# Loads of group 3 ahead of the bias wait, and another order of casts, masks and adds in the first groups

## The chip, the cores and the metric

The kernel runs on one core of a Trainium2 chip. The metric is the device time in microseconds (us) of one execution. The core has four compute engines that the text names as the profile does: PE (matrix multiply; PEld is its weight load), DVE (vector), ACT (scalar, with activation functions) and POOL (GpSimd); SP issues the DMAs. Each engine runs its own instructions strictly in the order in which they are written, and waits on semaphores where the code says so.

## The reference

For each of 128 samples x is a 64 x 256 array, u and v are the same 256 x 16 array of that sample, and W (256 x 256) and a bias are shared:

```python
z1 = einsum('bfi,bir->bfr', x, v) / 256
z  = einsum('bfr,bor->bfo', z1, u) / 16
y  = einsum('bfi,oi->bfo', x, W) + fc_bias + z + cond
return x + gelu(y)                       # exact gelu
```

## The kernel before, in words

The 128 samples are handled in G = 16 groups of 8. One group is 512 columns (8 samples of 64 rows) on 128 partitions, twice, since the 256 inputs are two chunks of 128 (chunk 0 and chunk 1). The input of a group is packed in one array of 896 KB: x0 and x1 (256 KB each), v (128 KB) and u (256 KB).

Each product is taken in split precision. A value is cast to a rounded high part (`x_hi`, `v_hl` first half, `u_hi`, `z1_hl`), and a subtraction gives the low part (`x_lo`, `v_hl` second half, `u_lo_bias`, `z1_rest`). Casts are on ACT, the low parts of x on DVE (in group 2 and 3 that of chunk 1 is on POOL, `split_x_last`), those of v and u on POOL.

For a group g the work runs so:

- ACT casts x, v and u when they have landed: `split_x(g)` (L287 by chunks for g under 4, L298 for a whole group after that), `split_v(g)` (L282), `split_u(g)` (L305).
- DVE takes the low part of x: `split_x_chunk` (L369) or `split_x` (L375). POOL takes the low parts of v (L233) and of u (L238).
- PE forms z1 in `ranks(g)` (L489), and x times W in `main(g)` (L498).
- DVE multiplies z1 with a block mask, `mask_z1(g)` (L390). ACT then rounds it twice, `round_z1(g)` (L311, L313), DVE takes the rest in `split_z1(g)` (L396, L399).
- PE adds the low-rank part and the bias in `finish(g)` (L538, L543). The bias enters as rows of `u_lo_bias`, which SP copies there with two small DMAs of 8 KB, `load_bias_rows(g)` (L159), from `bias_hl`, which DVE computes once (L425, L430, L433; `bias_lo_ready`).
- ACT applies gelu to the finished bank, `gelu(g)` (L318), DVE adds x in `add_residual(g)` (L380), and SP stores the group (L164).

The order is written out by hand, one list for each engine. PE's list runs `main` of groups 0 to 2 with `ranks` of groups 0 and 1 between them, then `finish(0)`, `ranks(2)`, `finish(1)`, `ranks(3)`, `main(3)`, `finish(2)`, and from group 4 on `ranks(g)`, `main(g)`, `finish(g - 1)`. From group 4 on DVE repeats `split_x(g + 1)`, `mask_z1(g)`, `add_residual(g - 2)`, `split_z1(g)`, and ACT repeats `split_x(g + 1)`, `split_v(g + 1)`, `gelu(g - 2)`, `split_u(g)`, `round_z1(g)`. This repeated part is called the loop below. What stands before it, for groups 0 to 3, is called the head.

Groups 0 to 3 are loaded in pieces (`load_piece`, L150), later ones whole (`load(g)`, L154). SP keeps LOOKAHEAD = 5 groups in flight: in its loop it issues `load(g + 5)`, waits for `finish(g)` to copy the bias rows of group g + 3, and then waits for `add_residual(g)` to store group g. All DMAs go through the one queue of SP. Buffers: two for `x_hi`, `x_lo`, `v_hl` and the banks of z1 (`pz`), three for `u_hi`, `u_lo_bias`, `z1_hl`, `z1_sel` and the banks of y (`py`), and none is reused for the raw input. On POOL `split_v(g)` from group 4 on (but the last) also waits for the low part of x of the same group.

Of the kernel before, what the change touches and what calls it, by code (L numbers as in the profile page):

```python
# [33 lines left out]
def low_rank_layer(nc, packed, wT, cond_fc_bias, out):  # L34
    with ExitStack() as ctx:
# [51 lines left out]
        bias_lo_ready = sem("bias_lo_ready")  # L87
# [58 lines left out]
        @block.sync  # L146
        def _(sp):
            def load_piece(g, piece):
                at, n = PIECES[piece]
                sp.dma_start(raw[:, g * IN_LEN + at:g * IN_LEN + at + n],  # L150
                             packed[g, :, at:at + n]).then_inc(early[g][piece], 16)

            def load(g):
                sp.dma_start(raw[:, g * IN_LEN:(g + 1) * IN_LEN], packed[g]).then_inc(landed[g], 16)  # L154

            def load_bias_rows(g):
                for half in range(2):
                    at = QR + half * QB
                    sp.dma_start(f32(flat(u_lo_bias[g % UBUFS][at:at + QB, :, :])),  # L159
                                 f32(bias_hl[QB * g:QB * (g + 1), half, :])).then_inc(bias_rows[g % UBUFS], 16)  # L160

            def store(g):
                sp.wait_ge(added, g + 1)
                sp.dma_start(out[g], x_of(g)).then_inc(stored, 16)  # L164

            for c in range(C):
                load_piece(0, f"x{c}")
                sp.dma_start(w_raw[:, c, :], wT[:, c, :]).then_inc(w_landed[c], 16)  # L168
            load_piece(0, "v")
            sp.dma_start(cond_fc[:, :], cond_fc_bias).then_inc(cond_landed, 16)  # L170
            for g in (1, 2):
                for piece in ("x0", "x1", "v"):
                    load_piece(g, piece)
            for g in range(2):
                load_piece(g, "u")
            sp.wait_ge(bias_lo_ready, 1)
            load_bias_rows(0)
            for piece in ("x0", "x1", "v"):
                load_piece(3, piece)
            load_bias_rows(1)  # L180
            for g in (2, 3):
                load_piece(g, "u")
            load_bias_rows(2)
            for g in range(EARLY, LOOKAHEAD):
                load(g)

            for g in range(G - 2):
                if EARLY <= g + LOOKAHEAD < G:
                    load(g + LOOKAHEAD)
                if g + UBUFS < G:  # L190
                    sp.wait_ge(y_done, g + 1)
                    load_bias_rows(g + UBUFS)
                store(g)

            for o in range(C):
                cols = slice(o * N, (o + 1) * N)
                sp.wait_ge(chunk_added, o + 1)
                sp.dma_start(out[G - 2, :, cols], x_of(G - 2)[:, cols]).then_inc(part_stored, 16)
            for n, (q, o) in enumerate(LAST_PARTS):
                cols = last_cols(q, o)  # L200
                sp.wait_ge(part_added, n + 1)
                sp.dma_start(out[LAST, :, cols], x_of(LAST)[:, cols]).then_inc(part_stored, 16)
            sp.wait_ge(stored, 16 * (G - 2))
            sp.wait_ge(part_stored, 16 * (C + len(LAST_PARTS)))

        @block.gpsimd
        def _(pool):
# [28 lines left out]
            def split_u(g):  # L236
                pool.wait_ge(u_hi_ready, g + 1)
                nc.gpsimd.tensor_tensor(flat(u_lo_bias[g % UBUFS][0:QR, :, :]), u_of(g)[0:QR, :],  # L238
                                        flat(f32(u_hi[g % UBUFS][0:QR, :, :])), ALU.subtract).then_inc(u_lo_ready, 1)

            def split_x_last(g):
                pool.wait_ge(x_hi_ready, x_hi_count(g, 1))
                nc.gpsimd.tensor_tensor(x_lo[g % 2][:, 1, :], x_of(g)[:, N:2 * N],
                                        f32(x_hi[g % 2][:, 1, :]), ALU.subtract).then_inc(x_lo_last_ready, 1)
# [7 lines left out]
            split_x_last(2)  # L252
            split_v(2)
            split_u(0)
            split_x_last(3)
            split_v(3)
            split_u(1)
            split_v(4)
            split_u(2)
            split_u(3)  # L260
            for g in range(4, LAST):
                split_v(g + 1)
# [4 lines left out]
        def _(act):  # L267
# [47 lines left out]
            def gelu(g):  # L315
                act.wait_ge(y_done, g + 1)
                y = py[g % YBUFS][:, :, :]
                nc.scalar.activation(y, y, ACT.Gelu).then_inc(gelu_done, 1)  # L318
# [8 lines left out]
            split_v(2)  # L327
            round_z1(0)
            split_u(0)
            split_x(3)  # L330
            split_v(3)
            round_z1(1)
            split_u(1)
            gelu(0)
            round_z1(2)
            split_x(4)
            split_v(4)
            gelu(1)
            split_u(2)
            round_z1(3)  # L340
            split_u(3)
            for g in range(4, LAST - 1):
                split_x(g + 1)
                split_v(g + 1)
# [18 lines left out]
        def _(dve):  # L363
# [76 lines left out]
            mask_z1(1)  # L440
            split_x_chunk(3, 0)
            split_z1(1)
            add_residual(0)
            mask_z1(2)
            split_x(4)
            split_z1(2)
            add_residual(1)
# [194 lines left out]
```

## Time and profile before

| what | value |
|---|---|
| median of 3 runs | 92.83 us (92.76 to 92.91) |
| the profiled execution's own time | 92.97 us |
| span of its instructions | 91.3 us |
| PE busy | 80.3 us (88%) |
| DVE busy | 76.1 us (83%) |
| ACT busy | 65.7 us (72%) |
| POOL busy | 40.0 us (44%) |
| granted PE clock, mean | 0.989 of full speed |
| DMA moved | 23.89 MB, 262 GB/s over the span |

Starts are microseconds from the first instruction of the span. The profiled execution's own time is longer than the span by 1.67 us, which lie outside the instructions. Busy times overlap one another, and consecutive instructions of one engine overlap by about 0.1 us, so the distance from start to start says more than a duration. A bracket at a row's end gives the time for which the engine was idle before it and what ended that.

### The profile page before, as it was taken

The numbers are of one execution on the slowest core, as the hardware profiler recorded it, in microseconds if no ns is written. First come the engines' busy times: TensorE is split into PE (matmuls) and PEld (weight loads), VectorE is DVE, ScalarE is ACT, GpSimd is POOL, SyncE is SP. The second block draws the span as 40 slices with busy tenths as digits, with TensorE's granted clock in tenths as the row PEclk, the third lists the DMA queues.
The fourth block names the chain that finished last, engine by engine and source line by source line (L and its number), as shares of the span: only waits on it lengthen the run. The fifth ranks groups of instructions, "written<-read, shape, count | busy, mean of one in ns | idle before, by whom it ended". The sixth has DMA issues, their size and how long they took to land.

```text
span 91.3 us, 1439 instructions
## 1 busy us (share of the span) xinstructions
PE 80.3 (88%) x473; PEld 68.9 (76%) x473; DVE 76.1 (83%) x96; ACT 65.7 (72%) x106; POOL 40.0 (44%) x47
## 2 busy tenths in 40 slices
PE   5869999989479959999999999999999999799810
PEld 3437678978268758989898989898989896799800
DVE  3675999770896699999999999999999999969920
ACT  6144976928809979797979797979797979739410
POOL 5436496940351480808080808080808086650000
PEclk9999999999999999999999999999999999999995
DMA  1799938889989909898999898989898606050594
GB/s 28 257 253 336 376 93 266 251 352 333 337 368 300 351 28 290 341 292 329 296 356 294 343 311 347 292 325 288 323 324 329 265 27 237 0 230 4 198 364 139
DMA packets 7545, 23.89 MB, mean 262 GB/s; under 512 B 945, under 2 KB 2225, under 8 KB 7537
## 3 DMA queue, kind: packets, MB, share of 16 engines
q1 hardware_dynamic: 7536, 23.79, 74.8%
q8 instruction: 4, 0.07, 0.3%
q14 instruction: 5, 0.03, 0.1%
HBM read 15.14 MB, written 8.39 MB: 258 GB/s over the span
## 4 chain that ended last, share of the span: by engine, by line
DVE 64%; DMA 10%; SPq 9%; ACT 6%; issue 4%; PE 2%; ACTq 0%
DVE x_lo L375 16%; DVE raw L380 16%; DVE pz L390 10%; DVE z_rest L396 9%; DVE z_hl L399 9%; DMA cond_fc<-cond_fc_bias 5%; DMA raw<-packed 5%; SPq L159 4%; SPq L150 4%; ACT x_hi L298 2%; PE py L498 2%; ACT z_hl L311 1%; DVE bias L425 1%; ACT py L318 1%; SPq L168 1%
## 5 line engine op out<-in xcount | busy, mean ns | idle before, releaser
L233 POOL TENSOR_TENSOR v_hl<-raw,v_hl 128x256 fp32r<-128x256 f32 x16 | 13.6, 850 | 32.4 <-DVE x_lo L375 29.3
L498 PE MATMUL py<-x_hi,w_hi 128*128 128x512 f32 (+1 forms) x68 | 25.1, 384 | 1.4 <-ACT w_hi L273 1.1
L498 PE MATMUL py<-x_lo,w_hi 128*128 128x512 f32 (+1 forms) x68 | 25.0, 383 | 0.1
L498 PE MATMUL py<-x_hi,w_lo 128*128 128x512 f32 (+1 forms) x68 | 24.7, 378 | 0.0
L238 POOL TENSOR_TENSOR u_lo_bias<-raw,u_hi 64x512 fp32r<-64x512 f32 x16 | 20.6, 1289 | 4.0 <-ACT u_hi L305 4.0
L311 ACT CAST z_hl<-pz 64x512 fp32r<-64x512 f32 x16 | 9.3, 581 | 13.5 <-DVE pz L390 13.5
L489 PE MATMUL pz<-x_hi,v_hl 128*128 128x256 f32 x64 | 16.2, 286 | 1.8 <-POOL v_hl L233 1.8
L380 DVE TENSOR_TENSOR raw<-py,raw 128x1024 f32<-128x1024 f32 x14 | 17.0, 1217 | 0.9 <-ACT py L318 0.7
L375 DVE TENSOR_TENSOR x_lo<-raw,x_hi 128x1024 fp32r<-128x1024 f32 x12 | 14.9, 1246 | 3.3 <-ACT x_hi L298 3.0
L489 PE MATMUL pz<-x_lo,v_hl 128*128 128x256 f32 x64 | 16.0, 283 | 0.0
L498 PEld LDWEIGHTS py<-x_hi,w_hi 128*128 128x128 f32 x68 | 12.6, 189 | 4.1 <-ACT x_hi L287 1.1
L318 ACT ACTIVATE py<-py 128x1024 f32<-128x1024 f32 x15 | 14.9, 999 | 0.0
L498 PEld LDWEIGHTS py<-x_hi,w_lo 128*128 128x128 f32 x68 | 12.7, 188 | 2.6 <-POOL w_lo L248 0.2
L498 PEld LDWEIGHTS py<-x_lo,w_hi 128*128 128x128 f32 x68 | 12.7, 189 | 2.5 <-DVE x_lo L369 0.8
L489 PEld LDWEIGHTS pz<-x_hi,v_hl 128*128 128x128 f32 x64 | 12.2, 191 | 2.8 <-issue 1.7
L396 DVE TENSOR_TENSOR z_rest<-pz,z_hl 64x512 f32<-64x512 f32 x16 | 10.9, 684 | 2.3 <-ACT z_hl L311 1.9
L298 ACT CAST x_hi<-raw 128x1024 fp32r<-128x1024 f32 x12 | 12.5, 1044 | 0.0
L538 PE MATMUL py<-z_hl,u_hi 128*128 128x256 f32 x64 | 10.7, 284 | 1.9 <-DVE z_hl L399 1.9
L489 PEld LDWEIGHTS pz<-x_lo,v_hl 128*128 128x128 f32 x64 | 12.3, 192 | 0.0
L538 PEld LDWEIGHTS py<-z_hl,u_hi 128*128 128x128 f32 x64 | 9.6, 189 | 3.2 <-DVE z_hl L399 2.3
L399 DVE TENSOR_TENSOR z_hl<-z_rest,pz 64x512 fp32r<-64x512 f32 x16 | 11.1, 692 | 0.6
L390 DVE TENSOR_TENSOR pz<-pz,mask 128x512 f32<-128x512 f32 x16 | 11.1, 697 | 0.4
(37 smaller groups left out, 78.0 us busy)
## 6 DMA issues: line engine op xcount, KB each, us to landing
raw<-packed SPq DMA_DIRECT2D x12, 896.0 KB, 7.0
outT<-raw SPq DMA_DIRECT2D x14, 512.0 KB, 3.9
raw<-packed SPq DMA_DIRECT2D x12, 256.0 KB, 4.1
raw<-packed SPq DMA_DIRECT2D x4, 128.0 KB, 4.5
u_lo_bias<-bias_hl SPq DMA_DIRECT2D x32, 8.0 KB
outT<-raw SPq DMA_DIRECT2D x2, 256.0 KB, 3.0
outT<-raw SPq DMA_DIRECT2D x4, 128.0 KB, 2.6
w_raw<-wT SPq DMA_DIRECT2D x2, 128.0 KB, 3.4
```

Of the source, the lines that this page charges most:

```text
L233: nc.gpsimd.tensor_tensor(v_hl[g % 2][:, :, 1, :], v_of(g).rearrange("p (a r) -> p a r", r=QR), f32(v_hl[g % 2][:, :, 0, :]), ALU.subtract ...
L238: nc.gpsimd.tensor_tensor(flat(u_lo_bias[g % UBUFS][0:QR, :, :]), u_of(g)[0:QR, :], flat(f32(u_hi[g % UBUFS][0:QR, :, :])), ALU.subtract). ...
L298: nc.scalar.copy(flat(x_hi[g % 2][:, :, :]), x_of(g)).then_inc(x_hi_ready, C)
L318: nc.scalar.activation(y, y, ACT.Gelu).then_inc(gelu_done, 1)
L375: nc.vector.tensor_tensor(flat(x_lo[g % 2][:, :, :]), x_of(g), flat(f32(x_hi[g % 2][:, :, :])), ALU.subtract).then_inc(x_lo_ready[1], 1)
L380: nc.vector.tensor_tensor(x_of(g), flat(py[g % YBUFS][:, :, :]), x_of(g), ALU.add).then_inc(added, 1)
L390: nc.vector.tensor_tensor(pz[g % 2][:, :], pz[g % 2][:, :], mask[:, :, :, :].rearrange("p q b f -> p (q b f)"), ALU.mult).then_inc(z1_mask ...
L396: nc.vector.tensor_tensor(z1_rest[g % 2][QR:P, :], pz[g % 2][0:QR, :], f32(z1_hl[g % ZBUFS][0:QR, :]), ALU.subtract).then_inc(z1_rest_read ...
L399: nc.vector.tensor_tensor(z1_hl[g % ZBUFS][QR:P, :], z1_rest[g % 2][QR:P, :], pz[g % 2][QR:P, :], ALU.add).then_inc(z1_split, 1)
L489: last = nc.tensor.matmul(pz[s][:, cols], v_hl[s][:, c * NQ + q, :, :].rearrange("p a r -> p (a r)"), x[s][:, c, cols], start=n == 1, stop ...
L498: return nc.tensor.matmul(y, w[:, c, o * P:(o + 1) * P], x[g % 2][:, c, cols], start=(c, n) == (0, 0), stop=False, skip_group_check=True)
L538: return nc.tensor.matmul(y, u_hi[g % UBUFS][:, q, o * P:(o + 1) * P], z1_hl[g % ZBUFS][:, q * QN:(q + 1) * QN], start=False, stop=False, ...
```

## The change

Three lists are reordered; no instruction is added or removed. On SP the three pieces x0, x1 and v of group 3 go ahead of the wait for the bias, the bias rows of groups 0 and 1 follow that wait together, and the load of group 4 goes ahead of the bias rows of group 2. On POOL the low parts of u of groups 1 and 2 are each one place earlier. On ACT the casts of u of groups 1, 2 and 3 are earlier, and the casts of x and v of group 4 stand ahead of the rounding of z1 of group 2. On DVE the mask of group 2 stands ahead of the addition of group 0.

```diff
@@ SP
             for g in range(2):
                 load_piece(g, "u")
-            sp.wait_ge(bias_lo_ready, 1)
-            load_bias_rows(0)
             for piece in ("x0", "x1", "v"):
                 load_piece(3, piece)
-            load_bias_rows(1)
+            sp.wait_ge(bias_lo_ready, 1)
+            for g in range(2):
+                load_bias_rows(g)
             for g in (2, 3):
                 load_piece(g, "u")
-            load_bias_rows(2)
             for g in range(EARLY, LOOKAHEAD):
                 load(g)
+            load_bias_rows(2)
@@ POOL
             split_u(0)
+            split_u(1)
             split_x_last(3)
             split_v(3)
-            split_u(1)
+            split_u(2)
             split_v(4)
-            split_u(2)
             split_u(3)
@@ ACT
             split_u(0)
+            split_u(1)
             split_x(3)
             split_v(3)
             round_z1(1)
-            split_u(1)
+            split_u(2)
             gelu(0)
-            round_z1(2)
             split_x(4)
             split_v(4)
+            round_z1(2)
             gelu(1)
-            split_u(2)
+            split_u(3)
             round_z1(3)
-            split_u(3)
@@ DVE
             split_z1(1)
+            mask_z1(2)
             add_residual(0)
-            mask_z1(2)
             split_x(4)
```

## Rows read from the trace of the kernel before

**Rows 1.** The page: transfer rate in 40 slices of the span, and the chain's shares.

```profile
GB/s 28 257 253 336 376 93 266 251 352 333 337 368 300 351 28 290 341 292 329 296 356 294 343 311 347 292 325 288 323 324 329 265 27 237 0 230 4 198 364 139
...
DVE 64%; DMA 10%; SPq 9%; ACT 6%; issue 4%; PE 2%; ACTq 0%
```

**Rows 2.** Timeline of DVE in the loop: start, duration, line, tiles.

```profile
30.31 1.47 DVE L375 TENSOR_TENSOR x_lo<-raw,x_hi 128x1024 fp32r<-128x1024 f32 x1 [0.72 <-ACT x_hi L298]
31.81 0.70 DVE L390 TENSOR_TENSOR pz<-pz,mask 128x512 f32<-128x512 f32 x1
...
33.66 0.68 DVE L396 TENSOR_TENSOR z_rest<-pz,z_hl 64x512 f32<-64x512 f32 x1
...
35.11 1.23 DVE L375 TENSOR_TENSOR x_lo<-raw,x_hi 128x1024 fp32r<-128x1024 f32 x1
```

**Rows 3.** Timeline of DVE in the head.

```profile
12.18 1.17 DVE L369 TENSOR_TENSOR x_lo<-raw,x_hi 128x512 fp32r<-128x512 f32 x1
...
14.82 0.70 DVE L390 TENSOR_TENSOR pz<-pz,mask 128x512 f32<-128x512 f32 x1
15.55 0.69 DVE L369 TENSOR_TENSOR x_lo<-raw,x_hi 128x512 fp32r<-128x512 f32 x1
...
23.01 1.23 DVE L375 TENSOR_TENSOR x_lo<-raw,x_hi 128x1024 fp32r<-128x1024 f32 x1 [2.25 <-ACT x_hi L298]
```

**Rows 4.** The chain that ended last, in order of time: start, us, what.

```profile
16.84 4.64 DMA raw<-packed
```

**Rows 5.** Timeline of ACT, head and first turn of the loop.

```profile
13.43 0.62 ACT L305 CAST u_hi<-raw 128x512 fp32r<-128x512 f32 x1
14.79 1.24 ACT L287 CAST x_hi<-raw 128x512 fp32r<-128x512 f32 x2 [0.74 <-DMA raw<-packed]
...
17.89 1.00 ACT L318 ACTIVATE py<-py 128x1024 f32<-128x1024 f32 x1
...
27.57 0.58 ACT L311 CAST z_hl<-pz 64x512 fp32r<-64x512 f32 x1 [2.84 <-DVE pz L390]
...
28.71 0.61 ACT L305 CAST u_hi<-raw 128x512 fp32r<-128x512 f32 x1
29.23 1.05 ACT L298 CAST x_hi<-raw 128x1024 fp32r<-128x1024 f32 x1
...
33.68 1.05 ACT L298 CAST x_hi<-raw 128x1024 fp32r<-128x1024 f32 x1
```

**Rows 6.** Timeline of SP: start and time of issue.

```profile
10.53 1.35 SPq L159 DMA_DIRECT2D u_lo_bias<-bias_hl  x2
...
14.62 0.92 SPq L150 DMA_DIRECT2D raw<-packed  x2
15.57 1.23 SPq L159 DMA_DIRECT2D u_lo_bias<-bias_hl  x2
```

**Rows 7.** DMA issues near 7.0, 15.1 and 20.6 us: count, KB, us to landing.

```profile
raw<-packed SPq DMA_DIRECT2D x2, 256.0 KB, 5.1
...
raw<-packed SPq DMA_DIRECT2D x1, 256.0 KB, 3.0
...
raw<-packed SPq DMA_DIRECT2D x1, 896.0 KB, 9.3
```

**Rows 8.** Timeline of POOL.

```profile
11.51 1.29 POOL L243 TENSOR_TENSOR x_lo<-raw,x_hi 128x512 fp32r<-128x512 f32 x1 [0.41 <-ACT x_hi L287]
...
14.12 1.29 POOL L238 TENSOR_TENSOR u_lo_bias<-raw,u_hi 64x512 fp32r<-64x512 f32 x1 [0.17 <-ACT u_hi L305]
...
17.36 0.74 POOL L233 TENSOR_TENSOR v_hl<-raw,v_hl 128x256 fp32r<-128x256 f32 x1
...
29.40 1.29 POOL L238 TENSOR_TENSOR u_lo_bias<-raw,u_hi 64x512 fp32r<-64x512 f32 x1 [3.07 <-ACT u_hi L305]
```

**Rows 9.** Timeline of PE: finish(0)'s last matmuls and the last one of ranks(2).

```profile
16.91 0.64 PE L543 MATMUL py<-z_sel,u_lo_bias 72*128 72x256 f32 x4
...
18.23 0.28 PE L489 MATMUL pz<-x_lo,v_hl 128*128 128x256 f32 x1
```

## The prediction

> **What bounds the kernel now.** I read the chain of waits first, then the timelines of DVE, ACT, POOL and SP, then the DMA issues with their landings. The chain is DVE for 64% of the span [rows 1]. In the loop DVE has no idle row: its instructions follow one another start to start. The low part of x takes 1.23 us of each turn [rows 2], mask and add together 1.85 us (31.81 to 33.66), the two steps of split_z1 1.45 us (33.66 to 35.11): about 4.55 us a turn. The change touches nothing there. So the question is when the loop starts, which is the low part of x of group 5 at 30.31 us [rows 2], and whether what is won by then survives to the end.
>
> Before that start DVE stands idle, and two of those waits are long and on the path. It waits 2.25 us until 23.01 for the cast of group 4 [rows 3], which waits for the load of group 4: issued at 16.84, landed 4.64 us later, at 21.48 [rows 4]. And it waits 0.72 us at 30.31 for the cast of group 5, which stands on ACT behind the cast of u of group 3 (28.71 to 29.23) [rows 2, 5].
>
> **The load of group 4.** SP's queue starts again at 10.53, when the bias is ready [rows 6]. With the change two pairs of bias rows come first: 1.35 and 1.23 us, with 0.04 us after each, so 10.53 + 1.39 + 1.27 = 13.19. Two loads of u take 0.95 us (14.62 to 15.57) [rows 6]. So the load of group 4 is issued at 14.14 instead of 16.84, 2.70 us earlier: three issues of group 3 (about 1.43 us, at half of 0.95 each) have moved to before 10.53, where SP only waited, and the bias rows of group 2 (1.27 us) behind it. With the same 4.64 us it lands at 18.8. It may lie behind u of groups 2 and 3: issued at about 13.2 and 13.7, and landing 3.0 us later as before [rows 7], at 16.7; 0.92 MB more at the 352 GB/s of slice 9, where it moved before [rows 1], are 2.6 us, so 19.3. Above that the bound is the old 21.48, since no byte has been put ahead of it. I take 18.8 to 19.3.
>
> **DVE until the low part of group 4.** Nothing changes before mask_z1(1) at 14.82 [rows 3]. ACT casts u of group 0 at 13.43 and, 0.52 us later (the distance 28.71 to 29.23), u of group 1: 13.95, ended 14.56 [rows 5]. Then x of group 3 starts at 14.47, not 14.79. Its pieces queue behind u of group 1, which was issued at about 7.2 and landed 5.1 us later, at 12.3 [rows 7]; x0, x1 and v (0.66 MB at the 376 GB/s of slice 5 [rows 1]) take 1.7 us more, so the last lands at 14.1, in time.
>
> POOL now takes the low part of u of group 1 right after that of group 0: 14.12 + 1.29 = 15.4 to 16.7 [rows 8]. DVE starts the low part of x of group 3, chunk 0, at 15.55 [rows 3], in the middle of it. The trace shows what that does. Chunk 0 of group 2 started at 12.18 under a POOL subtraction that ended at 12.80, and lasted until 13.35: 1.17 us instead of 0.69, ending 0.55 us after POOL [rows 3, 8]. The same shows at 30.31: 1.47 us, where POOL worked until 30.69 [rows 2, 8]. So I let it end at 16.66 + 0.55 = 17.21 instead of 16.24; POOL's next, x_lo of chunk 1, then waits in turn, until 17.2 + 1.15 = 18.35. The Trainium skill, page "SBUF — State Buffer", section "Who interferes with whom", says that a DVE instruction with two SBUF inputs and a GpSimd instruction that reads SBUF exclude each other, the second being blocked fully until the first ends. Taken literally, with no part of the blocked one overlapping, chunk 0 would need its 0.69 us from 16.66 on, and the sum below would be 3.11 us instead of 3.25 us; the row at 12.18 shows the smaller addition, so I keep that.
>
> Then DVE goes on: split_z1(1) 17.22 (its rounding on ACT, 0.32 us earlier than before like the cast of x ahead of it, is long done) plus 1.45 = 18.67. The mask of group 2 needs ranks(2), which ended at 18.23 + 0.28 = 18.51 [rows 9] and depends on nothing that moves; so mask(2) starts at 18.67, add(0) follows, and both are through after 1.85 us, at 20.52. Gelu(0) is ready for the add: ACT starts it at 17.6, after finish(0) (16.91 + 0.64 = 17.55) [rows 9], and 1.00 us later [rows 5] it is 18.6, against an add at about 19.3. ACT then has nothing before x of group 4 but its landing: at 18.8 to 19.3 it starts, and 1.08 us later (29.23 to 30.31 [rows 2, 5]) DVE could go, at 19.9 to 20.4. So DVE itself sets the time: x_lo of group 4 at **20.52 instead of 23.01, 2.49 us earlier**. A landing up to 19.4 costs nothing. POOL is through by then: 18.35, v of group 3 0.7 us [rows 8], u of group 2 1.29 us: 20.3. That cover is only 0.2 us thick.
>
> **From group 4 to the loop.** From 23.01 to the rounding of group 3 on ACT at 27.57 the trace has 4.56 us of DVE work without a gap [rows 3, 5], and the inputs (rounding of group 2 at about 20.4, gelu(1) at about 21.6 to 22.7) come in time in the new order too. So the rounding of group 3 starts at 25.08. The instruction after its two casts starts 1.14 us later (27.57 to 28.71 [rows 5]); that was the cast of u and is now the cast of x of group 5, which saves **0.52 us**. 26.22 plus 1.08 gives x_lo of group 5 at 27.30, instead of 30.31: 3.01 us. Cast of u of group 3 goes before the rounding, where ACT waits for the mask anyway (2.84 us of idle time before [rows 5]); without that cover it would cost its 0.52 us again. POOL's low part of u of group 3 moves with it, from 29.40 to about 23.5, and is gone when DVE starts: x_lo of group 5 takes 1.23 us instead of 1.47 [rows 2]. That is **0.24 us** more. 2.49 + 0.52 + 0.24 is **3.25 us** at mask(4). The moved loads of group 3 by themselves give nothing on DVE's path: cast 0.32 us earlier, x_lo waits for POOL. Their worth is that the queue behind them is shorter.
>
> **The sum.** 92.97 - 3.25 = 89.72 us for the profiled execution. It stood 0.14 above the median 92.83, so 89.58; I say 89.6. After mask(4) every list is the old one and moves as a whole.
>
> **Rivals.**
> 1. *Load of group 4 late.* It still shares a queue that was about full. Each microsecond after 19.4 costs one: landing at 21.48 gives 2.1 us, 91.7. Against it: 2.70 us earlier issue with fewer bytes ahead.
> 2. *DVE and POOL collide once more.* If POOL is 0.2 us later than worked out, the low part of u of group 2 meets x_lo of group 4; the price reaches 1.1 us, 90.7.
> 3. *Loads of the loop fall behind,* and the start won is given back. Load 6 is issued after add(0), at about 20.9, 0.3 us later than before, and needed at 33.68 - 3.25 = 30.4 [rows 5]. With its old 9.3 us [rows 7] it lands at 30.2. It was slow for the load of group 5 ahead of it, which now moves earlier, so I give this little; but with 3 us more of delay all is lost and the time is 92.8, no change. Slice 15, at 28 GB/s [rows 1], shows that the queue had run empty before the loop's rhythm set in.
> 4. *Slower: bias rows behind the loads.* The rows of group 0 are issued at 10.53 as before, but 0.66 MB now stand ahead. finish(0) needs them at 16.91 [rows 9]. The trace has no landing for them. If the queue keeps order they land soon after 14.1 and cost nothing; if they took as long as the slowest load, 9.3 us [rows 7], after their second issue at 11.3, finish(0) would go on at 20.6, 3.7 us late, and all behind it too (ranks(2), then mask(2), which has 0.16 us to spare): the time is 89.6 + 3.5 = 93.1. It decides from a landing at about 20.3 on. The Trainium skill, page "DMA: Bandwidth & Descriptors", section "Queues, rings and completion order", says that a DMA engine takes descriptors in the order of the ring: by that rule the rows do wait behind the loads of group 3, and no longer than those take.
>
> **How the numbers follow.** The forecast has 0.62 (its own range 89.2 to 90.1, from 0.14 and 0.3 us on the lock and the landing). Rival 1 has 0.12, rival 2 0.08, rival 3 0.07, rival 4 0.07; 0.04 stay for less collision than I count, below 89.2. The range 89.0 to 91.2 takes in the forecast, rival 2, that rest and half of rival 1. Within 0.2% (0.19 us) of the median is about what a measurement of this kernel can tell from no change. Forecast, rivals 1 and 2, the rest, and a part of rival 3 are faster: 0.89. The other part of rival 3 is no change: 0.04. Rival 4 is slower: 0.07.
>
> **What would show it.** In the profile after: load of group 4 issued near 14.1 and landed before 19.4; the low part of x of group 3 lasting about 1.65 us; x_lo of group 4 near 20.5 with no wait of 2 us; x_lo of group 5 near 27.3, 1.23 us long; then 4.55 us turns without idle time. It is wrong if finish(0) waits after 17, if ACT waits for group 4 beyond 19.4, or if a cast in the loop waits for its load.

## The result: 0.8 us instead of the 3.2 us forecast

The changed kernel takes **91.98 us** (median of 4 runs, 91.84 to 92.10), the kernel before 92.81 us beside it: a ratio of 0.9895, with the 95% interval 0.9871 to 0.9919. It is faster, but by 0.83 us, and 89.6 us with its range up to 91.2 missed it. The profiled execution took 92.1 us, its span is 90.4 us.

The chain of waits of the changed kernel, read as in [rows 1] and [rows 4]: first the transfer rate in 40 slices and the shares from the page, then three pieces of the chain in order of time (start, us, what).

```profile
GB/s 32 249 257 310 382 354 137 315 223 376 296 292 330 344 112 317 330 306 310 283 336 365 279 317 300 353 286 319 325 328 334 267 27 239 0 239 4 199 363 137
...
DVE 64%; DMA 14%; SPq 6%; ACT 6%; issue 3%; PE 2%; ACTq 0%
```

```profile
14.68 7.05 DMA raw<-packed
21.83 1.05 ACT x_hi L298
22.91 1.23 DVE x_lo L375
```

The load of group 4 was issued 2.16 us earlier than in [rows 4] (16.84), but it took 7.05 us instead of 4.64. It landed at 21.73, against 21.48 before. The DMA share of the chain rose from 10% to 14%: the wait at SP became a longer transfer. Slice 9 (18.1 to 20.3 us; a slice is 90.4 / 40 = 2.26 us) moved 223 GB/s, where slice 9 of [rows 1] has 352.

The timeline of DVE, where [rows 2] and [rows 3] have the old one:

```profile
14.38 0.70 DVE L390 TENSOR_TENSOR pz<-pz,mask 128x512 f32<-128x512 f32 x1
15.15 3.87 DVE L369 TENSOR_TENSOR x_lo<-raw,x_hi 128x512 fp32r<-128x512 f32 x1
...
20.50 0.70 DVE L390 TENSOR_TENSOR pz<-pz,mask 128x512 f32<-128x512 f32 x1
21.23 1.22 DVE L380 TENSOR_TENSOR raw<-py,raw 128x1024 f32<-128x1024 f32 x1
22.91 1.23 DVE L375 TENSOR_TENSOR x_lo<-raw,x_hi 128x1024 fp32r<-128x1024 f32 x1 [0.46 <-ACT x_hi L298]
...
29.69 1.23 DVE L375 TENSOR_TENSOR x_lo<-raw,x_hi 128x1024 fp32r<-128x1024 f32 x1 [0.19 <-ACT x_hi L298]
30.95 0.70 DVE L390 TENSOR_TENSOR pz<-pz,mask 128x512 f32<-128x512 f32 x1
...
34.24 1.23 DVE L375 TENSOR_TENSOR x_lo<-raw,x_hi 128x1024 fp32r<-128x1024 f32 x1
```

Two things happened ahead of 22.91. The low part of x of group 3, chunk 0, took 3.87 us where 0.69 stood in [rows 3]. And the low part of x of group 4 waited another 0.46 us for its cast. So it started at 22.91, only 0.10 us earlier than the 23.01 of [rows 3]. From there to the low part of group 5 it is 6.78 us (22.91 to 29.69); that is the forecast's distance (20.52 to 27.30), against 7.30 before. The loop's turn is 4.55 us (29.69 to 34.24), as before. At mask(4) the gain is 31.81 - 30.95 = 0.86 us: 0.10 from the start of group 4, 0.52 from the cast of u of group 3, 0.24 from the low part of group 5 without POOL beside it.

POOL, ACT and SP over the same stretch, in this order, one timeline each, in the places of [rows 8], [rows 5] and [rows 6]:

```profile
14.68 2.55 POOL L238 TENSOR_TENSOR u_lo_bias<-raw,u_hi 64x512 fp32r<-64x512 f32 x2
17.18 1.30 POOL L243 TENSOR_TENSOR x_lo<-raw,x_hi 128x512 fp32r<-128x512 f32 x1
18.43 1.18 POOL L233 TENSOR_TENSOR v_hl<-raw,v_hl 128x256 fp32r<-128x256 f32 x1
```

```profile
17.78 1.01 ACT L318 ACTIVATE py<-py 128x1024 f32<-128x1024 f32 x1 [0.18 <-PE py L543]
21.83 1.04 ACT L298 CAST x_hi<-raw 128x1024 fp32r<-128x1024 f32 x1 [3.04 <-DMA raw<-packed]
```

```profile
11.08 2.60 SPq L159 DMA_DIRECT2D u_lo_bias<-bias_hl  x4
13.73 0.91 SPq L150 DMA_DIRECT2D raw<-packed  x2
14.68 0.43 SPq L154 DMA_DIRECT2D raw<-packed  x1
15.16 1.23 SPq L159 DMA_DIRECT2D u_lo_bias<-bias_hl  x2
```

POOL worked without a gap from 14.68 on: two low parts of u, then chunk 1 of x. DVE's instruction, started at 15.15, ended at 19.02, which is 0.54 us after chunk 1 ended on POOL (17.18 + 1.30 = 18.48). It was let in behind the third POOL instruction, not the first; the next one, the low part of v, then stretched to 1.18 us in its turn. ACT waited 3.04 us for the load of group 4 after it had finished gelu(0).

So the prediction met two waits side by side: a late load and a collision with POOL. With the load alone in time, DVE would have been ready at 22.45 (21.23 + 1.22); with the collision alone gone, the load's landing at 21.73 would still have held it. The experiments take them apart.

### The profile page after: what moved, and what is told of

Read it like the earlier page. It is cut to its first block, busy times and chain, and to the rows that moved or that the text cites. A ratio compares the mean times of both kernels' runs of the same rounds, so it can differ in the third digit from the quotient of the medians.

```text
span 90.4 us, 1439 instructions
## 1 busy us (share of the span) xinstructions
PE 81.9 (91%) x473; PEld 71.3 (79%) x473; DVE 77.7 (86%) x96; ACT 65.5 (72%) x106; POOL 40.9 (45%) x47
## 4 chain that ended last, share of the span: by engine, by line
DVE 64%; DMA 14%; SPq 6%; ACT 6%; issue 3%; PE 2%; ACTq 0%
DVE raw L380 16%; DVE x_lo L375 16%; DVE pz L390 10%; DVE z_rest L396 9%; DVE z_hl L399 9%; DMA raw<-packed 8%; DMA cond_fc<-cond_fc_bias 6%; SPq L159 3%; SPq L150 2%; ACT x_hi L298 2%; PE py L498 2%; ACT z_hl L311 1%; ACT py L318 1%; SPq L168 1%; DVE bias L425 1%
## 5 line engine op out<-in xcount | busy, mean ns | idle before, releaser
L233 POOL TENSOR_TENSOR v_hl<-raw,v_hl 128x256 fp32r<-128x256 f32 x16 | 14.1, 881 | 33.7 <-DVE x_lo L375 30.4
L498 PE MATMUL py<-x_hi,w_hi 128*128 128x512 f32 (+1 forms) x68 | 25.6, 392 | 0.7 <-ACT w_hi L273 0.5
L238 POOL TENSOR_TENSOR u_lo_bias<-raw,u_hi 64x512 fp32r<-64x512 f32 x16 | 20.6, 1292 | 1.6 <-ACT u_hi L305 1.6
L489 PE MATMUL pz<-x_hi,v_hl 128*128 128x256 f32 x64 | 16.8, 293 | 0.5 <-POOL v_hl L233 0.5
L489 PE MATMUL pz<-x_lo,v_hl 128*128 128x256 f32 x64 | 16.5, 289 | 0.0
L489 PEld LDWEIGHTS pz<-x_hi,v_hl 128*128 128x128 f32 x64 | 12.8, 200 | 1.2 <-DVE x_lo L375 0.9
L489 PEld LDWEIGHTS pz<-x_lo,v_hl 128*128 128x128 f32 x64 | 12.8, 200 | 0.0
L538 PEld LDWEIGHTS py<-z_hl,u_hi 128*128 128x128 f32 x64 | 10.1, 197 | 3.0 <-DVE z_hl L399 2.0
```

What stands on the lines that cost most here:

```text
L233: nc.gpsimd.tensor_tensor(v_hl[g % 2][:, :, 1, :], v_of(g).rearrange("p (a r) -> p a r", r=QR), f32(v_hl[g % 2][:, :, 0, :]), ALU.subtract ...
L489: last = nc.tensor.matmul(pz[s][:, cols], v_hl[s][:, c * NQ + q, :, :].rearrange("p a r -> p (a r)"), x[s][:, c, cols], start=n == 1, stop ...
L498: return nc.tensor.matmul(y, w[:, c, o * P:(o + 1) * P], x[g % 2][:, c, cols], start=(c, n) == (0, 0), stop=False, skip_group_check=True)
L538: return nc.tensor.matmul(y, u_hi[g % UBUFS][:, q, o * P:(o + 1) * P], z1_hl[g % ZBUFS][:, q * QN:(q + 1) * QN], start=False, stop=False, ...
```

## The experiments

The kernels of each of the four groups below ran on one chip, with runs of the kernel before beside them (medians 93.47, 93.78, 93.12 and 93.54 us in the four groups), so ratios are compared, not microseconds. "Group 4" below is the start of the low part of x of group 4 on DVE. The distance from mask_z1(1) to it takes out a head that starts a little earlier or later; the forecast's was 20.52 - 14.82 = 5.70 us.

### The parts alone

**The changed kernel again**, with no edit, on this chip:

> The changed kernel, profiled once more. Theory 'steady': the late landing of the load of group 4 (issued 14.68, 7.05 us) comes from the new order of the queues and engines and shows again, at 6.5 to 7.5 us; x_lo of group 4 again near 22.9; time 91.8 to 92.1. Theory 'chance': the transfers vary from one execution to the next; the load takes 4.6 to 6 us this time, and x_lo of group 4 starts where DVE lets it, near 22.4. Both theories: x_lo of group 3, chunk 0, on DVE takes 3 to 4 us under three POOL instructions in a row.

Measured: 92.19 us, ratio 0.984 [0.9749, 0.9932]. The load was issued at 14.04 and took 6.9 us, chunk 0 took 2.92 us, group 4 started at 22.13. Both waits are there again, each a little smaller.

**POOL's old list**, all else as in the change:

```diff
             split_u(0)
-            split_u(1)
             split_x_last(3)
             split_v(3)
-            split_u(2)
+            split_u(1)
             split_v(4)
+            split_u(2)
             split_u(3)
```

> The changed kernel with the POOL list of the kernel before. Theory 'lock chain': POOL's instructions in a row held DVE; with the old list, chunk 0 of group 3 on DVE meets at most u of group 0 and perhaps x_lo of chunk 1, so it takes 0.7 to 1.7 us and not 3.87, and the second half of z1 of group 1 is ready near 18 instead of 20.47. If the load of group 4 was late for its own reasons ('load'), the time stays at 91.7 to 92.0, as the cast of group 4 waits for it all the same; if it was late because DVE and POOL blocked each other, it lands in about 4.6 us, x_lo of group 4 starts near 20.7 and the time is 89.6 to 90.2.

Measured: 91.94 us, ratio 0.9819 [0.9735, 0.9902], no different from the change itself. Its DVE timeline and its chain:

```profile
14.29 0.70 DVE L390 TENSOR_TENSOR pz<-pz,mask 128x512 f32<-128x512 f32 x1
15.06 1.05 DVE L369 TENSOR_TENSOR x_lo<-raw,x_hi 128x512 fp32r<-128x512 f32 x1
...
23.08 1.23 DVE L375 TENSOR_TENSOR x_lo<-raw,x_hi 128x1024 fp32r<-128x1024 f32 x1 [2.67 <-ACT x_hi L298]
```

```profile
14.28 7.62 DMA raw<-packed
```

Chunk 0 is back at 1.05 us, so POOL's row of instructions was what stretched it. But nothing is won: DVE now waits 2.67 us for the load, which took 7.62 us. The load's delay is therefore not a consequence of the collision.

**SP's old list**, all else as in the change:

```diff
+            sp.wait_ge(bias_lo_ready, 1)
+            load_bias_rows(0)
             for piece in ("x0", "x1", "v"):
                 load_piece(3, piece)
-            sp.wait_ge(bias_lo_ready, 1)
-            for g in range(2):
-                load_bias_rows(g)
+            load_bias_rows(1)
             for g in (2, 3):
                 load_piece(g, "u")
+            load_bias_rows(2)
             for g in range(EARLY, LOOKAHEAD):
                 load(g)
-            load_bias_rows(2)
```

> The changed kernel with the SP list of the kernel before, so that the load of group 4 is issued near 16.8 instead of 14.7. Theory 'load': it takes 4.6 us again, lands near 21.5 as in the other two, and the time is 91.8 to 92.1: the earlier issue was worth nothing. Theory 'lock chain': the time is the same too, since DVE is held until about 22.4; x_lo of group 3, chunk 0, lasts 3 to 4 us here as well. A rival, that the earlier issue was what won the 0.8 us, gives 92.6 to 92.9.

Measured: 92.55 us, ratio 0.9877 [0.9835, 0.992]. The gain stays without SP's part. The forecast of 4.6 us for the load was missed: in the profiled execution (93.44 us, above that median) it was issued at 16.46, behind a pair of rows as in the kernel before, and took 6.6 us. Chunk 0 took 3.80 us.

**SP's new list alone**, on the kernel before:

```diff
-            sp.wait_ge(bias_lo_ready, 1)
-            load_bias_rows(0)
             for piece in ("x0", "x1", "v"):
                 load_piece(3, piece)
-            load_bias_rows(1)
+            sp.wait_ge(bias_lo_ready, 1)
+            for g in range(2):
+                load_bias_rows(g)
             for g in (2, 3):
                 load_piece(g, "u")
-            load_bias_rows(2)
             for g in range(EARLY, LOOKAHEAD):
                 load(g)
+            load_bias_rows(2)
```

> The kernel before with only the SP list of the changed one. Here no chain of POOL instructions meets DVE. If the order of the transfers makes the load of group 4 slow, it takes 6.5 to 7.5 us again; if the blocking of DVE and POOL made it slow, it takes 4.6 to 5 us and lands near 19 to 19.5. In both cases the old lists of ACT and DVE (rounding of group 2 first, the cast of u of group 3 in the way) leave x_lo of group 4 near 22.5 to 23.0 and the time at 92.3 to 92.9.

Measured: 93.3 us, ratio 0.9994 [0.9954, 1.0033]: no change. The load was issued at 14.18 and took 7.4 us. It landed at 21.6, no earlier than before, and chunk 0 took 2.87 us beside POOL. So issuing it 2.7 us earlier brought nothing with ACT, DVE and POOL in their old order (group 4 started at 23.51). The low part of group 5 lasted 1.46 us after 0.72 us of idle time, as in [rows 2]: the 0.52 and 0.24 us belong to the other lists.

### What makes the load late

All four have POOL's old list, so that the collision doesn't hide the load. Only the order on SP's queue differs.

**The bias rows of group 3 out of the way** of the transfer (they are issued at 17.8 in the changed kernel, while it runs):

```diff
                     load(g + LOOKAHEAD)
+                if g == 0:
+                    store(0)
                 if g + UBUFS < G:
                     sp.wait_ge(y_done, g + 1)
                     load_bias_rows(g + UBUFS)
-                store(g)
+                if g > 0:
+                    store(g)
```

> The changed kernel with the old POOL list, as the run with that list, in which DVE waited 2.67 us for group 4, whose load took 7.65 us; now the bias rows of group 3 are issued behind the store of group 0 (near 21) and not at 17.5, in the middle of that load. Theory 'small copies': issuing those two small copies stalls the load in flight; without them it takes 4.6 to 5.2 us, lands at 18.9 to 19.5, x_lo of group 4 starts near 20.4 to 20.7 and the time is 89.4 to 90.0. Theory 'rate': the transfers as a whole deliver no faster here; the load still takes 7 to 7.7 us, x_lo of group 4 starts near 23 and the time stays at 91.3 to 92.3.

Measured: 92.02 us, ratio 0.9823 [0.9745, 0.9901]; the load was issued at 14.06 and took 7.3 us. Those rows are not the cause.

**u of groups 2 and 3 ahead of the wait for the bias**, so that their pieces follow those of group 3 without a pause:

```diff
                 load_piece(3, piece)
+            for g in (2, 3):
+                load_piece(g, "u")
             sp.wait_ge(bias_lo_ready, 1)
             for g in range(2):
                 load_bias_rows(g)
-            for g in (2, 3):
-                load_piece(g, "u")
```

> The changed kernel with the old POOL list and, besides, the loads of u of groups 2 and 3 ahead of the bias wait too, so that the load of group 4 is issued near 13.2 and the queue does not run empty. Theory 'small copies': it is through, or nearly so, before the rows of group 3 are issued near 17.5, lands at 18 to 18.7, and the time is 89.4 to 90.0. Theory 'rate': the load lands at 21 to 22 whatever its issue, and the time stays at 91.3 to 92.3.

Measured: 90.76 us, ratio 0.967 [0.9581, 0.9759]. The DMA issue view near 13.86 (count, KB, us to landing):

```profile
raw<-packed SPq DMA_DIRECT2D x1, 896.0 KB, 4.9
```

Issued 0.8 us earlier than in the change, the load took 4.9 us. The pieces of u were still moving: issued at 9.32 and 9.81, they landed at 15.6 and 16.3 (the view of issues near 9.6, median of the two):

```profile
raw<-packed SPq DMA_DIRECT2D x2, 256.0 KB, 6.4
```

The second landed 2.4 us after the issue of the load; in the change it was 2.5 us (17.2 against 14.68). So a load is not slow for the mere reason that pieces ahead of it still move when it is issued. Chunk 0 took 3.31 us here, although POOL's list is the old one: POOL's instructions happened to follow one another without a gap (starts at 14.82, 16.06, 17.32); the load landed at 18.8 and group 4 started at 21.95, set by the collision.

**The bias rows of group 2 ahead of the load of group 4:**

```diff
                 load_piece(g, "u")
+            load_bias_rows(2)
             for g in range(EARLY, LOOKAHEAD):
                 load(g)
-            load_bias_rows(2)
```

> The changed kernel with the old POOL list and the bias rows of group 2 ahead of the load of group 4 again, which is issued near 15.6, with the load of group 5 right behind it. If rows between the two loads held the load of group 4, it now takes 4.6 to 5.2 us, lands at 20.2 to 20.8 and the time is 90.5 to 91.1. Theory 'small copies' of group 3, issued near 17.5 in the middle of it: 6 to 7 us, landing near 22, time 91.3 to 92.3. Theory 'rate': landing 21.5 to 22 as well.

Measured: 90.62 us, ratio 0.967 [0.959, 0.975]. The chain has the load so:

```profile
15.20 4.67 DMA raw<-packed
```

It was issued 1.1 us later than in the kernel with the rows of group 3 moved, and landed 1.5 us earlier (19.87 against 21.35). DVE still waited 1.08 us for its cast (group 4 at 21.05). One line of SP's list is worth the larger part of what the change had missed, once POOL's chain is gone too.

**Both edits of SP together** (rows of group 3 late, u ahead):

```diff
                 load_piece(3, piece)
+            for g in (2, 3):
+                load_piece(g, "u")
             sp.wait_ge(bias_lo_ready, 1)
...
+                if g == 0:
+                    store(0)
...
-                store(g)
+                if g > 0:
+                    store(g)
```

> Both together: old POOL list, u of groups 2 and 3 ahead of the bias wait, bias rows of group 3 behind the store of group 0. Theory 'small copies': landing at 18 to 18.5, x_lo of group 4 at about 20.4 where DVE lets it, time 89.3 to 89.9. Theory 'rate': landing at 21 or later, time above 91.

Measured: 90.22 us, ratio 0.9636 [0.9564, 0.9707]. The load took 5.0 us, and for once neither wait is there. DVE:

```profile
15.40 0.70 DVE L393 TENSOR_TENSOR pz<-pz,mask 128x512 f32<-128x512 f32 x1
16.13 0.69 DVE L372 TENSOR_TENSOR x_lo<-raw,x_hi 128x512 fp32r<-128x512 f32 x1
...
19.15 0.70 DVE L393 TENSOR_TENSOR pz<-pz,mask 128x512 f32<-128x512 f32 x1 [0.72 <-PE pz L492]
19.88 1.23 DVE L383 TENSOR_TENSOR raw<-py,raw 128x1024 f32<-128x1024 f32 x1
21.02 1.22 DVE L378 TENSOR_TENSOR x_lo<-raw,x_hi 128x1024 fp32r<-128x1024 f32 x1
```

From mask(1) to group 4 it is 5.62 us (15.40 to 21.02), with no wait for the cast; the forecast had 5.70. Its parts differ: no collision (0.69 us), but mask(2) waits 0.72 us for PE.

### Each of the two waits by itself, and a better kernel

**The one line of SP, with POOL's new list**: the changed kernel with the load in time.

```diff
                 load_piece(g, "u")
+            load_bias_rows(2)
             for g in range(EARLY, LOOKAHEAD):
                 load(g)
-            load_bias_rows(2)
```

> The changed kernel with one line moved: the bias rows of group 2 ahead of the load of group 4, its POOL list kept. With the old POOL list this order landed that load 4.7 us after its issue, near 19.9, and DVE took x_lo of group 4 at 21.05, loop start (x_lo of group 5) 27.83. Theory 'both waits': with the load in time, the POOL chain sets the time: x_lo of group 3, chunk 0, takes 2.9 to 3.9 us, x_lo of group 4 starts at 21.8 to 22.4 without waiting for its cast, loop start 28.6 to 29.2, 0.8 to 1.3 us later than with the old POOL list; time 91.3 to 91.9. Theory 'load alone': the POOL list costs nothing once the load is in time; loop start 27.8, time as there, 90.3 to 90.8.

Measured: 91.12 us, ratio 0.9765 [0.9721, 0.981]. The load took 4.6 us (issued at 15.56). DVE and POOL:

```profile
15.01 0.70 DVE L390 TENSOR_TENSOR pz<-pz,mask 128x512 f32<-128x512 f32 x1
15.74 2.92 DVE L369 TENSOR_TENSOR x_lo<-raw,x_hi 128x512 fp32r<-128x512 f32 x1
...
22.01 1.22 DVE L375 TENSOR_TENSOR x_lo<-raw,x_hi 128x1024 fp32r<-128x1024 f32 x1
```

```profile
14.29 2.55 POOL L238 TENSOR_TENSOR u_lo_bias<-raw,u_hi 64x512 fp32r<-64x512 f32 x2 [0.16 <-ACT u_hi L305]
16.81 1.30 POOL L243 TENSOR_TENSOR x_lo<-raw,x_hi 128x512 fp32r<-128x512 f32 x1
18.06 1.18 POOL L233 TENSOR_TENSOR v_hl<-raw,v_hl 128x256 fp32r<-128x256 f32 x1
```

This is the collision alone: 7.00 us from mask(1) to group 4, with no wait for the load, against 5.62 without a collision. So it costs about 1.4 us in the profiles once the load is in time; by ratios it is nearer 0.9 us (0.9765 here against 0.967 with POOL's old list and the same queue, where the intervals just overlap and DVE had the 1.08 us of wait left). DVE started during the second low part of u, stayed out beyond its end and through the whole of chunk 1 (to 16.81 + 1.30 = 18.11), and ended 0.55 us after that (18.66).

**The rows of group 2 behind the load of group 5**, POOL's old list: are rows behind a load what delays it?

```diff
                 load_piece(g, "u")
-            for g in range(EARLY, LOOKAHEAD):
-                load(g)
+            load(4)
+            load(5)
             load_bias_rows(2)
 
             for g in range(G - 2):
-                if EARLY <= g + LOOKAHEAD < G:
+                if EARLY + 2 <= g + LOOKAHEAD < G:
```

> Old POOL list; queue: u of groups 2 and 3, then the loads of groups 4 and 5 back to back, then the bias rows of group 2. Theory 'no gap ahead': a whole load that starts while the pieces ahead of it still move does not start on all DMA engines together and is slow; the load of group 4 takes 6.5 to 7.5 us again, time 91.3 to 92.3. Theory 'rows behind': it was slow because rows follow it; here the load of group 5 follows, it takes 4.6 to 5.4 us, lands near 19, time 89.4 to 90.1.

Measured: 92.29 us, ratio 0.9909 [0.9866, 0.9951]. The load of group 4, issued at 13.85, took longest of all:

```profile
13.85 8.08 DMA raw<-packed
```

No rows stand directly behind it here, but the load of group 5. Rows behind it are not the cause.

**The load of group 4 in four pieces** (x0, x1, v, u), POOL's old list, in the place that the change gave it:

```diff
-            for g in range(EARLY, LOOKAHEAD):
-                load(g)
+            for piece in ("x0", "x1", "v", "u"):
+                at, n = PIECES[piece]
+                sp.dma_start(raw[:, 4 * IN_LEN + at:4 * IN_LEN + at + n],
+                             packed[4, :, at:at + n]).then_inc(landed[4], 16)
             load_bias_rows(2)
...
-                    act.wait_ge(landed[g], 16)
+                    act.wait_ge(landed[g], 64 if g == 4 else 16)
```

> Old POOL list and the order of the changed kernel's queue, but group 4 is loaded in four column pieces of 128 and 256 KB (packets of 1 and 2 KB, as the groups before it) instead of one load with packets of 7 KB. Theory 'no gap ahead': whatever follows directly behind the pieces of u starts out of step and is slow, landing 21 to 22, time 91.3 to 92.3. Theory 'packet size': only the large packets suffer; pieces go on at the 360 to 380 GB/s of the pieces before, the last lands at 18.8 to 19.5, time 89.4 to 90.1.

Measured: 90.16 us, ratio 0.9678 [0.9623, 0.9733]. The pieces were issued from 14.48 to 16.33, and ACT's wait ended with the last landing, at 20.4. That is about 1 us earlier than the whole load in the same place (21.35 with the rows of group 3 moved, 21.90 with POOL's old list alone), and 1.6 us later than the 18.8 of the forecast: the same bytes behind the same pieces come sooner in small transfers, though not as soon as forecast.

**The best order found**, POOL's old list:

```diff
             sp.wait_ge(bias_lo_ready, 1)
-            for g in range(2):
-                load_bias_rows(g)
-            for g in (2, 3):
-                load_piece(g, "u")
-            for g in range(EARLY, LOOKAHEAD):
-                load(g)
+            load_bias_rows(0)
+            load_piece(2, "u")
+            load_bias_rows(1)
+            load(4)
             load_bias_rows(2)
+            load_piece(3, "u")
```

> A version made from what the runs showed: old POOL list; queue: bias rows of group 0, u of group 2, bias rows of group 1, load of group 4, bias rows of group 2, u of group 3. The load of group 4 is issued near 13.5 with rows ahead of it, as in both orders in which it was fast. If what lies directly ahead decides, it lands at 18.2 to 18.8, DVE takes x_lo of group 4 at 20.0 to 20.5 without a wait, time 89.3 to 90.0. If its nearness to the pieces of group 3 makes it slow again, it lands near 20.5 and the time is 90.5 to 91.2.

Measured: **89.81 us** (88.96 to 90.11), ratio 0.9626 [0.9567, 0.9684]. It beats both kernels; from the kernel with both edits of SP (0.9636) it can't be told. Its chain and DVE:

```profile
13.51 6.19 DMA raw<-packed
```

```profile
14.66 0.70 DVE L389 TENSOR_TENSOR pz<-pz,mask 128x512 f32<-128x512 f32 x1
15.39 0.69 DVE L368 TENSOR_TENSOR x_lo<-raw,x_hi 128x512 fp32r<-128x512 f32 x1
...
20.89 1.23 DVE L374 TENSOR_TENSOR x_lo<-raw,x_hi 128x1024 fp32r<-128x1024 f32 x1 [0.55 <-ACT x_hi L297]
```

The load lands at 19.70, no full relief (6.19 us), but early enough: 0.55 us of wait are left.

### Rows between, or a queue that has emptied?

**The kernel before again**, one execution, with no edit:

> The kernel before, profiled once more. If its 4.64 us for the load of group 4 belong to its order (bias rows of group 2 directly ahead), they repeat within 4.4 to 5.2 us; if they were chance, it takes 6 us or more. DVE takes x_lo of group 4 within 0.5 us of 23.0.

Measured: 93.2 us; the load was issued at 16.52 and took 5.5 us, between the two ranges; group 4 started at 23.25. The old order's 4.64 us of [rows 4] varies by about a microsecond.

**A wait for u of group 2 ahead of the load**, with no rows between, POOL's old list:

```diff
                 load_piece(g, "u")
+            sp.wait_ge(early[2]["u"], 16)
             for g in range(EARLY, LOOKAHEAD):
                 load(g)
```

> Old POOL list and the changed queue order, but SP waits until u of group 2 has landed before it issues the load of group 4, near 16.2; no rows stand between. Theory 'emptied queue': the engines have finished u of group 3 when it starts, so it takes 4.6 to 5.2 us and lands near 21, time 91.0 to 91.8. Theory 'rows ahead': without rows directly ahead it is slow whatever its issue, 6.5 to 8 us, landing near 23.5, time above 93.

Measured: 91.04 us, ratio 0.9729 [0.9588, 0.9869]. Its chain:

```profile
13.39 2.75 DMA raw<-packed
16.16 4.60 DMA raw<-packed
```

SP idles until the piece has landed, issues the load 2.1 us later than the kernel with the rows of group 3 moved, and has it 0.6 us sooner (20.76 against 21.35). Rows ahead are not needed; a wait in which the queue runs empty is enough. It was not quite empty at the issue: u of group 3 landed at 16.8, 0.6 us later, and from 16.5 to 17.0 us no packet began. The rate shows the difference. In windows of half a microsecond (start:end, length, busy us and counts of PE, PEld, DVE, ACT and POOL, granted clock, DMA share, GB/s), first of the changed kernel, then of this one:

```profile
18.50:19.00 0.50, 0.20 (x2) 0.00 (x0) 0.50 (x1) 0.29 (x1) 0.50 (x1) 1.00 0.57 174
19.00:19.50 0.50, 0.00 (x0) 0.00 (x0) 0.47 (x2) 0.00 (x0) 0.50 (x1) 1.00 0.68 186
19.50:20.00 0.50, 0.00 (x0) 0.00 (x0) 0.47 (x2) 0.00 (x0) 0.50 (x2) 1.00 0.65 215
```

```profile
18.50:19.00 0.50, 0.50 (x6) 0.50 (x5) 0.22 (x1) 0.33 (x1) 0.50 (x1) 1.00 1.06 444
19.00:19.50 0.50, 0.22 (x2) 0.01 (x1) 0.48 (x1) 0.00 (x0) 0.50 (x1) 1.00 0.99 416
19.50:20.00 0.50, 0.27 (x2) 0.30 (x3) 0.49 (x1) 0.00 (x0) 0.13 (x1) 1.00 1.10 406
```

While both loads of 896 KB are under way, 174 to 215 GB/s move in the one (the DMA engines are busy for a share of 0.57 to 0.68) and 406 to 444 in the other (0.99 to 1.10).

**Rows between, no idle time**, POOL's old list:

```diff
             sp.wait_ge(bias_lo_ready, 1)
-            for g in range(2):
-                load_bias_rows(g)
+            load_bias_rows(0)
             for g in (2, 3):
                 load_piece(g, "u")
-            for g in range(EARLY, LOOKAHEAD):
-                load(g)
+            load_bias_rows(1)
+            load(4)
             load_bias_rows(2)
```

> Old POOL list; queue: bias rows of group 0, u of groups 2 and 3, bias rows of group 1, load of group 4, issued near 14.0 while the pieces of u still move, with rows directly ahead. Theory 'emptied queue': it starts out of step and takes 6.5 to 7.7 us, landing near 21, time 91.0 to 92.0. Theory 'rows ahead': it takes 4.6 to 5.2 us and lands near 19, time 89.6 to 90.4.

Measured: 90.37 us, ratio 0.9657 [0.9489, 0.9825]. The load was issued at 14.32, behind one pair of rows (13.05 to 14.32), and took 6.1 us: between the two groups.

### All orders beside one another

| what stands ahead of the load of group 4 on SP | issued | last u landed, us after that issue | took, us | landed |
|---|---|---|---|---|
| two u pieces, directly (change; its repeat; POOL old; SP alone; rows of group 3 late; load 5 behind) | 13.85 to 14.68 | 2.4 to 2.6 | 7.05; 6.9; 7.6; 7.4; 7.3; 8.1 | 21.0 to 21.9 |
| u pieces, then one pair of rows (last kernel; best order, with one u piece) | 14.32; 13.51 | 1.8; 1.7 | 6.1; 6.2 | 20.4; 19.7 |
| u pieces, then one pair of rows, rows of group 1 ahead of the u pieces (rows of group 2 first; the one line) | 15.20; 15.56 | 1.2; 1.2 | 4.7; 4.6 | 19.9; 20.2 |
| u pieces, then SP waits for the first | 16.16 | 0.6 | 4.6 | 20.8 |
| u pieces without a pause behind those of group 3, then two pairs of rows (u ahead; both edits) | 13.86; 13.74 | 2.4; 2.5 | 4.9; 5.0 | 18.8; 18.7 |
| old order (before; before again; SP's old list) | 16.84; 16.52; 16.46 | 1.2; 1.5; 1.7 | 4.64; 5.5; 6.6 | 21.5; 22.1; 23.1 |

In all rows but the fifth SP issues the pieces of u after its wait for the bias, the first of them 0.9 to 2.8 us ahead of the load, and the load's time follows the third column: 4.6 to 4.7 us up to 1.2, 5.5 at 1.5, 6.1 to 6.6 at 1.7 to 1.8, 6.9 to 8.1 at 2.4 to 2.6. The fifth row, with the first piece issued 4.3 to 4.5 us ahead, breaks this. Counted from the landing of the last u, the load took 2.5 us there in both kernels, 3.4 to 4.9 us in the rows between, and 4.5 to 5.5 us in the first row. The kernel with the load in pieces is left out.

Against the runs of before: the change 0.9895 and 0.984; the collision removed alone 0.9819; the load in time alone 0.9765; the load earlier and POOL's old list 0.967 (u ahead), 0.967 (rows of group 2 first), 0.9636 (both edits) and 0.9626 (best order). Of these four only 0.9636 showed neither wait in its profile. The forecast's 3.25 us were a ratio of 0.965.

## Why the prediction was wrong

**The load of group 4: the step that failed.** The prediction put its landing at "18.8 to 19.3", from the old 4.64 us, or from 0.92 MB at 352 GB/s behind the last u. The issue came as worked out: 3.60 us behind the start of the bias rows (11.08 to 14.68; forecast 3.61), only the bias itself was ready 0.55 us later. But the duration did not carry over. In [rows 4] the load stood behind a pair of rows, and the last u landed 1.2 us after its issue; in the new place it stands directly behind the two pieces of u, the last landed 2.5 us after its issue, and there it took 6.9 to 8.1 us in six profiles. The other term, 2.6 us behind the last u, failed too: u landed at 17.2 (16.7 forecast, with the bias 0.55 us late), and the load 4.6 us after it. Only with u ahead was that term met, with 2.5 us. The bound was named (21.48, since no byte had been put ahead) and it was exceeded by 0.25 us. Rival 1 had this place and this price: at one microsecond for each after 19.4, the landing at 21.73 costs 2.33 us, so 91.9 us against a median of 91.98. It had 0.12 only, because the earlier issue was taken for an earlier landing.

**The low part of x of group 3: the second step that failed,** hidden under the first. The 1.65 us came from a DVE instruction under a single POOL instruction, in [rows 3] and [rows 8]. It held there and did not for a row of them: 3.87, 2.92, 2.92 and 3.80 us with POOL's new list, and 2.87, 3.31 and 3.33 us with the old list where x of group 3 was cast early enough for POOL to run without a gap. Where POOL had a gap it was 0.69 to 1.10 us. A row without a gap is not the whole condition: with the rows of group 2 first it was 1.15 us although POOL shows no gap, and in the change DVE went in ahead of the low part of v, which had no gap before it either. In each of these collisions DVE ended some 0.55 us after the POOL instruction that let it in, as the prediction read from [rows 3] and [rows 8]; which instruction that is was the error. Rival 2 foresaw a second collision, at u of group 2 and the low part of group 4; the one that came was at chunk 0 itself. The Trainium skill, page "SBUF — State Buffer", section "Who interferes with whom", has the second instruction blocked until the first has ended. These rows show more than that: in the changed kernel DVE stayed blocked across the ends of the two low parts of u, up to the end of chunk 1, so here the measurement decides.

**Why neither explains the loss alone.** Both waits end long after the forecast's 20.52: the collision alone would hold group 4 until 22.45, the load held it until 22.91. Removing the collision alone gave nothing that can be told from the change (0.9819 [0.9735, 0.9902] against 0.984 [0.9749, 0.9932]), putting the load in time alone gave part of it (0.9765 [0.9721, 0.981], against 0.9895 [0.9871, 0.9919] for the change), both together gave about the 3.25 us (0.9636 [0.9564, 0.9707] against 0.965). That the sum came out there does not make its steps right: the path that reached it has no collision and a 0.72 us wait for PE, which the forecast didn't have.

**What held.** From the low part of group 4 to that of group 5: 6.78 us, as forecast, in the change and its repeat (22.13 to 28.91), so 0.52 and 0.24 us are shown; with SP's list alone they are absent. The turns of the loop stayed at 4.55 us, and what was won by mask(4) (0.86 us) is there in the span (0.9 us): rival 3, loads falling behind, did not come. Rival 4, bias rows behind the loads, did not come either: finish(0) ran at 16.63 without a wait between its two parts (16.63 and 17.10, as 16.44 and 16.91 before). The Trainium skill, page "DMA: Bandwidth & Descriptors", section "Queues, rings and completion order", says that a DMA engine takes descriptors in ring order. The rows being there at 17.10, behind loads of group 3 that had landed by 14.8, agrees with it; no profile shows when they landed.

**What stays open.** Why a load of 896 KB directly behind the pieces of u runs at about half the rate is not shown. The collision (POOL's old list), the rows of group 3, and rows behind the load at all are ruled out by runs. That pieces still move at its issue is not enough: with u ahead they did, and the load took 4.9 and 5.0 us. Those two kernels differ from the change in two things at once: the pieces of u are issued some 4 us ahead of it, and two pairs of rows stand between; no run separates these. For the other orders a wait alone suffices. Size bears on it: in pieces the same bytes came about 1 us sooner, in one kernel. The old order gave 4.64 and 5.5 us in one execution each, and 6.6 us with the other lists new, so part of any single duration here is spread.

## What to carry to other kernels

A transfer's duration belongs to its place in the queue: when moving a load ahead, don't carry its old duration along, look at what will be landing around its issue, and don't take an earlier issue for an earlier landing. A collision of DVE and POOL can last over several POOL instructions that follow without a gap (up to three here), not only the one that is running; where POOL had a gap, DVE got in. And where two waits end close together, an experiment that removes one can show little or nothing; remove both before judging either.

## What the runs showed of the hardware

- A later issue can land earlier: issued at 14.06 a load of 896 KB landed at 21.35, issued at 16.16 after a wait for the first u piece at 20.76, and at 15.20 behind a pair of small copies at 19.87.
- A DVE subtraction that takes 0.69 us alone was held to 3.87 us by three POOL instructions in a row, and the POOL instruction after it, of 0.74 us otherwise [rows 8], then took 1.18.
- In the profiled execution of the change PE idled from 18.70 to 20.50, and its clock was then granted at 0.50, the 1.2 GHz level, until 23.7 (first fence below, columns as in the windows above). In the kernel before a gap from 23.90 to 25.70 was followed by 1.00, 2.4 GHz (second fence, of the kernel before). In the repeat of the change the clock was 1.00 throughout the span, with both waits in place, so it is no part of the explanation.

```profile
18.70:20.50 1.80, 0.00 (x1) 0.00 (x0) 1.70 (x4) 0.09 (x1) 1.80 (x2) 0.99 0.73 232
20.50:23.70 3.20, 3.18 (x15) 3.18 (x16) 2.71 (x3) 1.83 (x4) 0.33 (x1) 0.50 0.78 315
```

```profile
23.90:25.70 1.80, 0.00 (x0) 0.00 (x0) 1.71 (x3) 0.83 (x2) 1.32 (x2) 1.00 1.01 412
25.70:28.00 2.30, 2.27 (x17) 2.13 (x18) 1.83 (x2) 0.43 (x1) 0.63 (x1) 1.00 0.76 313
```
